# Keys of two wide attentions: split on ScalarE and VectorE, then turned by a DMA, where TensorE turned them

## The diff under test

The keys are scaled and split while the tokens still lie on the partitions, and the two 16-bit halves are then turned by a DMA:

- ScalarE's `keys_hi` reads the keys' bank, multiplies by the inverse root and writes the high half into a new tile `k16`, one instruction for each tile of keys. It stands at the end of the step in the first attention and before the probabilities in the second, and waits for the Newton steps.
- VectorE's `keys_low` makes the low half from the bank, the root and the high half, one instruction for each tile of keys. `kn` and the old `kT_lo` are gone. In the first attention it stands behind `maxima` and `add` of the next step, and a weight's low piece (`weights_low`) has moved there too, from the end of the step before. `values_low` is what is left of the old `keys`.
- SyncE's `turn_keys` turns both halves in one DMA (4 runs of 128 x 128 in the first attention, 2 in the second) into `kT`, which now holds two units. It stands in SyncE's order behind the probabilities of the step, ahead of the step's weight loads.
- TensorE's `turn_k` is gone. The scores wait for the DMA of their unit (`w_kturned`), and `project_kv` waits until the bank's keys and values have been split.

```diff
-        kn_pair = sb("kn", [2, 2 * P], F32)
-        kn = kn_pair[:, 0]
+        kn = sb("kn", [P], F32)
+        k16 = sb("k16", [2, 4 * P], F16)
...
-        kT_hi, kT_lo = sb("kT_hi", [4 * S], F16), sb("kT_lo", [4 * S], F16)
+        kT = sb("kT", [2, 4 * S], F16)
...
+            def turn_keys(n, u):
+
+                U = n * UNITS + u
+                runs = 2 * TILES[n]
+                sp.wait_ge(w_khi, U + 1)
+                sp.wait_ge(w_klo, U + 1)
+                if U >= 2:
+                    sp.wait_ge(w_scores, U - 1)
+                sp.dma_start_transpose(kT[:, u % 2, 0:runs * S].rearrange("p (r t) -> p r t", r=runs),
+                                       k16[:, u % 2, 0:runs * P]).then_inc(w_kturned[u % 2], 16)
+
             for n in range(2):
+                turn_keys(n, 0)
+                turn_keys(n, 1)
                 for s in range(UNITS):
                     turn_probs(n, s)
+                    if s < UNITS - 2:
+                        turn_keys(n, s + 2)
                     for k in wide_loads(n, s):
...
                 def scores(U, s):
-                    pe.wait_ge(w_klo, U + 1)
+                    pe.wait_ge(w_kturned[s % 2], 16 * (U // 2 + 1))
...
                 def project_kv(U, s):
                     b, sl = (s + 2) % B, (par_a + (s + 2) // B) % 2
+                    if s >= 0:
+                        pe.wait_ge(w_vlo, U + 1)
+                        pe.wait_ge(w_klo, U + 1)
...
                 def attend(U, s):
+                    pe.wait_ge(w_vlo, U)
...
-                    if s < UNITS - 1:
-                        turn_k(U, s)
...
+                def keys_hi(u, chain):
+
+                    act.wait_ge(w_vlo, n * UNITS + u + 1)
+                    act.wait_ge(w_newton, 3 * chain)
+                    if n or u >= 2:
+                        act.wait_ge(w_kturned[u % 2], 16 * ((n * UNITS + u) // 2))
+                    for j in range(tiles):
+                        op = act.activation(k16[:, u % 2, j * P:(j + 1) * P], kv_bank(u)[:, 2 * j * P:(2 * j + 1) * P], ACT.Copy,
+                                            scale=rms_r[:, (u - 2) % 8, 4 + j:5 + j])
+                    op.then_inc(w_khi, 1)
...
                         probs_hi()
-                        keys_T()
                         keys()
...
                     for k, p in wide_pieces(n, s):
                         high(k, p)
+                    if tiles == 2 and has_k:
+                        keys_hi(s + 2, chain)
...
                 def keys_low(s):
-                    dve.wait_ge(w_khi, n * UNITS + s + 2)
-                    dve.tensor_tensor(kT_lo[:, 0:width], kv_bank(s + 1)[:, 0:width], kT_hi[:, 0:width],
-                                      ALU.subtract).then_inc(w_klo, 1)
+                    dve.wait_ge(w_khi, n * UNITS + s + 3)
+                    for j in range(tiles):
+                        op = dve.scalar_tensor_tensor(k16[:, s % 2, (tiles + j) * P:(tiles + j + 1) * P],
+                                                      kv_bank(s)[:, 2 * j * P:(2 * j + 1) * P], rms_r[:, s % 8, 4 + j:5 + j],
+                                                      k16[:, s % 2, j * P:(j + 1) * P], ALU.mult, ALU.subtract)
+                    op.then_inc(w_klo, 1)
...
                     maxima()
                     if tiles == 2:
                         add()
+                        weights_low(s - 1)
+                        keys_turned_low(s - 1)
                         inverse()
                         out_lo()
                         probs_lo()
-                        keys_T_low()
                         means()
                         queries_low()
                         roots()
-                        weights_low(s)
```

More of the change, by code:

```diff
@@ L442, in build @@
             sem(n) for n in ("ln_aggr", "ln_est", "ln_act", "ln_newton", "ln_shift", "ln_norm", "ln_T", "ln_hi", "ln_lo"))
-        (w_kvproj, w_qproj, w_kT, w_sums, w_scores, w_attn, w_out) = (
-            sem("w_" + n) for n in ("kvproj", "qproj", "kT", "sums", "scores", "attn", "outp"))
+        (w_kvproj, w_qproj, w_sums, w_scores, w_attn, w_out) = (
+            sem("w_" + n) for n in ("kvproj", "qproj", "sums", "scores", "attn", "outp"))
         w_sqlo = sem("w_sqlo")
         w_turned_hi, w_turned = sem("w_turned_hi"), sem("w_turned")
+        w_kturned = [sem(f"w_kturned{i}") for i in range(2)]
         (w_exp, w_sqq, w_log, w_rms0, w_vhi, w_phi, w_qhi, w_khi, w_ohi) = (
@@ L972, in scores @@
                         mm = passes(bank[S0 + bk][:, at:at + width],
-                                    [(qh_hi[:, half, q], qh_lo[:, half, q], kT_hi[:, 0:width], kT_lo[:, 0:width])])
+                                    [(qh_hi[:, half, q], qh_lo[:, half, q], kT[:, s % 2, 0:width], kT[:, s % 2, width:2 * width])])
                     mm.then_inc(w_scores, 1)
@@ L1019, in project_q @@
                         mm.then_inc(w_qproj, 1)
[L1021 to L1025, removed]
                 def sum_q(U, s):
@@ L1515, in prologue @@
                     queries(3)
+                    keys_hi(0, n * CHAINS + 3)
                     query_root(2, 4)
-                    act.wait_ge(w_kT, U + 1)
-                    act.activation(kT_hi[:, 0:width], kv_bank(0)[:, 0:width], ACT.Copy).then_inc(w_khi, 1)
                     act.wait_ge(w_kvproj, U + 2)
@@ L1524, in prologue @@
                     query_root(3, 6)
+                    keys_hi(1, n * CHAINS + 5)
                     for k, p in wide_pieces(n, -1):
@@ L2074, in refine, with values_low @@
                     dve.wait_ge(w_newton, chain * 3)
-                def keys(s):
+                def values_low(s):
                     kv = kv_bank(s)[:, 0:tiles * 256].rearrange("p (j s) -> p j s", j=tiles)
-                    dve.tensor_tensor(kn_pair[:, s % 2, 0:width].rearrange("p (j d) -> p j d", j=tiles), kv[:, :, 0:P],
-                                      rms_r[:, s % 8, 4:nr].unsqueeze(2).broadcast_to([P, tiles, P]), ALU.mult)
                     v = (s + 2) % 4
@@ L2122, in prologue @@
                     mean_keys(-2)
+                    values_low(-2)
                     refine(-2, first + 3, 4, nr)
-                    keys(-2)
                     mean_q(2)
                     queries(3)
+                    keys_low(-2)
                     refine(-2, first + 4, 0, 4)
-                    keys_low(-1)
                     mean_keys(-1)
+                    values_low(-1)
                     refine(-1, first + 5, 4, nr)
-                    keys(-1)
                     mean_q(3)
@@ L2134, in prologue @@
                     refine(-1, first + 6, 0, 4)
-                    if n == 0:
-                        for k, p in wide_pieces(n, -1):
-                            low(k, p)
+                    if n == 1:
+                        keys_low(-1)
                 def step(s):
@@ L2221, in means @@
                             mean_k()
+                            values_low(s)
                     def roots():
@@ L2226, in roots @@
                             refine(s, chain, 0 if has_q else 4, nr if has_k else 4)
-                        if has_k:
-                            keys(s)
                     def weights_low(s):
```

13 lines of the change are left out of this document (4 added, 9 removed).

## What the kernel has to compute

```
kv = jnp.concatenate([context, latents], axis=1)
...
q = rms_norm(q, q_norm_w)
k = rms_norm(k, k_norm_w)
qg = q.reshape(bsz, KV_HEADS, groups, q_len, HEAD_DIM)
scale = 1.0 / np.sqrt(HEAD_DIM)
scores = jnp.einsum('bhgqd,bhkd->bhgqk', qg, k) * scale
probs = jax.nn.softmax(scores.astype(jnp.float32), axis=-1).astype(q.dtype)
out = jnp.einsum('bhgqk,bhkd->bhgqd', probs, v)
...
return out @ Wo
```

## Where the time went without the edit

| what | value |
|---|---|
| median of three runs | 2238.76 us |
| the profiled execution | 2241.83 us |
| its span | 2240.0 us |
| busy: TensorE (PE), VectorE (DVE), ScalarE (ACT) | 2048.7, 1636.6, 1317.0 us |
| granted TensorE clock, mean | 0.973 |
| chain that ended last | PE 52%, DVE 26%, ACT 13%, issue 6% |
| first wide attention | scores from 462.0 us to about 1174 us |
| second wide attention | scores from 1608.0 us to about 2125 us |

### Its profile

How to read it: one execution, slowest core, us unless ns; L and a number is a source line. 1 busy time by engine, 2 the same in 40 slices (tenths; PEclk the granted TensorE clock), 3 DMA queues, 4 the chain that set the end, 5 groups by cost and what they waited for, 6 DMA issues and landing times.

```text
span 2240.0 us, 40241 instructions
## 1 busy us (share of the span) xinstructions
PE 2048.7 (91%) x14386; PEld 1185.1 (53%) x14432; DVE 1636.6 (73%) x4203; ACT 1317.0 (59%) x3849; POOL 207.5 (9%) x211
## 2 busy tenths in 40 slices
PE   3887999989999999999985798999899999999888
PEld 2554444466666666666642555444455555555444
DVE  6676555777777777777767667756899999999873
ACT  3665212277777777777653566334688888887621
POOL 3664000000000000000000355000000000000010
PEclk8999999999999999999997999999999999999989
DMA  4000111123433343333331000111032332333200
GB/s 191 20 11 2 57 57 56 58 48 82 89 67 76 70 92 76 67 78 73 77 66 29 4 36 2 59 55 57 24 81 60 79 81 64 69 81 74 53 6 38
DMA packets 215511, 132.49 MB, mean 59 GB/s; under 512 B 206224, under 2 KB 206224, under 8 KB 207888
## 3 DMA queue, kind: packets, MB, share of 16 engines
q1 hardware_dynamic: 215312, 129.91, 23.2%
HBM read 77.44 MB, written 2.10 MB: 36 GB/s over the span
## 4 chain that ended last, share of the span: by engine, by line
PE 52%; DVE 26%; ACT 13%; issue 6%; POOL 1%; another core or an unknown queue 1%; DMA 0%; SPq 0%; ACTq 0%; DVEq 0%; POOLq 0%
PE bank L643 47%; ACT probs L1545 5%; DVE hid L2202 4%; ACT hid L1586 4%; DVE rawmax L2153 3%; DVE bd_lo L2091 2%; DVE wa_lo L1708 2%; DVE qT_lo L2088 2%; ACT oT_hi L1576 1%; PE bank L754 1%; DVE v_lo L2081 1%; DVE wo_lo L1708 1%; DVE kT_lo L2096 1%; DVE xnT_lo L1775 1%; PE bank L770 1%
## 5 line engine op out<-in xcount | busy, mean ns | idle before, releaser
L643 PE MATMUL bank<-xnT_hi,wa_hi 128*128 128x512 f16 x736 | 279.0, 379 | 4.9 <-PE bank L643 2.6
L643 PE MATMUL bank<-xnT_lo,wa_hi 128*128 128x512 f16 x736 | 279.1, 379 | 0.0
L643 PE MATMUL bank<-xnT_hi,wa_lo 128*128 128x512 f16 x736 | 279.0, 379 | 0.0
L1545 ACT ACTIVATE probs<-bank,negmax,rms_r 128x256 f32<-128x256 f32 x256 | 141.2, 561 | 214.3 <-DVE negmax L2158 214.3
L643 PE MATMUL bank<-wo_hi,oT_hi 128*128 128x512 f16 x576 | 222.4, 386 | 30.5 <-DVE oT_lo L2192 28.6
L2202 DVE SCALAR_TENSOR_TENSOR hid<-probs,inv_total,hid 128x256 f16<-128x256 f32 (+1 forms) x512 | 180.0, 414 | 81.2 <-ACT hid L1586 81.0
L643 PE MATMUL bank<-wo_lo,oT_hi 128*128 128x512 f16 x576 | 222.5, 386 | 0.0
L643 PE MATMUL bank<-wo_hi,oT_lo 128*128 128x512 f16 x576 | 222.3, 386 | 0.0
L643 PE MATMUL bank<-wa_hi,xnT_hi 128*128 128x512 f16 (+3 forms) x640 | 203.7, 324 | 5.3 <-DVE xnT_lo L1775 2.0
L643 PE MATMUL bank<-wa_lo,xnT_hi 128*128 128x512 f16 (+3 forms) x640 | 203.5, 323 | 0.0
L643 PE MATMUL bank<-wa_hi,xnT_lo 128*128 128x512 f16 (+3 forms) x640 | 203.4, 323 | 0.0
(11 more groups left out here) (266 smaller groups left out, 5049.2 us busy)
## 6 DMA issues: line engine op xcount, KB each, us to landing
raw<-in_w_qkv_dram SPq DMA_DIRECT2D x18, 1536.0 KB, 6.7
raw<-in_w_out_dram SPq DMA_DIRECT2D x18, 1024.0 KB, 5.2
raw<-in_w_ffn_dram SPq DMA_DIRECT2D x15, 1024.0 KB, 4.9
pT<-hid SPq DMA_TRANSPOSE x256, 3.1
raw<-in_w_ffn0d_dram SPq DMA_DIRECT2D x7, 512.0 KB, 3.5
x<-in_x_dram SPq DMA_DIRECT2D x4, 512.0 KB, 5.5
expert_b<-in_expert_b_dram SPq DMA_DIRECT2D x1, 2048.0 KB, 9.4
raw<-in_w_ffn3b_dram SPq DMA_DIRECT2D x2, 1024.0 KB, 5.2
```

What stands on the lines that cost most here:

```text
L643: mm = pe.matmul(dst, l, r, start=start and k == 0, stop=stop and k == n - 1)
L1545: op = act.activation(probs[:, par, h * width:(h + 1) * width], src, ACT.Exp, bias=negmax[:, par, h:h + 1], scale=scale, accum_out=total[: ...
```

## Expected

VectorE's loop with ScalarE bounds the first attention, TensorE the second. First attention's middle -29.7, start -6, end -4, second attention -6, loads +2: -43.7 us, so 2195.0 us; range 2184 to 2214.

## Measured

The edit saved 1.3% of the run time.

The changed kernel takes **2209.97 us** (median of four runs, 2205.61 to 2211.04) against 2238.37 us of the kernel before in four runs (2237.87 to 2238.91): a ratio of **0.9869 [0.9852, 0.9887]**, 28.4 us less. The forecast was 2195.0, in a range of 2184 to 2214. Cut at the first scores of certain units, the two spans compare like this.

A forecast was written before the change was run, and what follows sets the result against it.

The forecast's parts named there:

- Rival 1: First attention: VectorE's loop still bounds; at 10.9 us a step the middle saves 17 us instead of 30; 2213 us, chance 0.16.
- rival 2: Loads of both weights each delay `attend` and the keys by 1 us, 14 us for some 14 loads: 2207 us, chance 0.06.
- What bounds: First attention: loop of VectorE and ScalarE, 11.21 us a step against TensorE's 10.82; second attention: TensorE, 8.19 us a step.
- TensorE loses `turn_k`: TensorE's step shortens by 0.22 us to 10.60 in the first attention; the second's middle gains 6.1 us.
- VectorE's loop and the gap: First attention: loop falls from 11.21 to 9.8 us, 0.8 under TensorE's step; moved work fits the idle 1.76 us.
- The keys' DMA: Issued about 5 us into a first-attention step, landing at 7.5 to 8.1 of 10.6 us, in time: cost 0.
- Rival 3: First attention: keys' DMA lands too late; at 7 us after issue a step is 12.0 us: 2287 us, chance 0.05.
- The weight loads move ahead of the probabilities' DMAs.: First attention: probabilities land 1 to 3.1 us after a load, costing 0 to 1.3 us for seven loads; 2 us taken.
- Start and end: First attention: start -6 us (-2 to -9), its scores beginning 1.1 to 1.7 later; end -4 us (-3 to -5).
- The start of the second attention: Gains and loses as the first attention's start does, on a smaller scale: 0 us (-3 to +3).
- Between the attentions: Stretch from the first attention's unit 63 to the second attention: forecast difference 0 us.
- the sum of 43.7: Whole kernel: all terms together save 43.7 us, taking the median to 2195.0 us; chance 0.70.

The follow-up runs named there:

- experiment 5: Kernel with loads ahead of the keys' transpose in the first attention alone, its weight's low piece put back at the end of VectorE's step: 2195.93 us, 0.9796.
- experiment 1: Changed kernel with SyncE's weight loads put ahead of the keys' transpose in both attentions: 2219.38 us, 0.9902.
- experiment 4: Kernel before, with only the weight's low piece moved into the gap ahead of the inverse in the first attention; TensorE still turns the keys: 2218.02 us, 0.9897.
- experiment 6: Changed kernel with one more matmul of 128 x 512 in every unit's query projection, 0.216 us each: 2230.04 us.
- experiments 3: Changed kernel with the weight loads put ahead of the keys' transpose in the first attention alone: 2190.67 us, 0.9763 against the kernel before.

## Review

### Why the prediction came out as it did

The time lies in the range, but 15 us above the number, and by another case than the likeliest. The range held the measured time because it had been stretched to take in rivals 1 and 2. By its own steps:

- **What bounds.** Right. The kernel before waits for VectorE's loop in the first attention and for TensorE in the second (one matmul more: +0.9 and +11.9 us).
- **TensorE loses `turn_k`.** Right: steps of 10.60 to 10.61 us in the first attention and 8.01 in the second, and -4.9 us in its middle for a forecast of -6.1 (the steps with a handover of a weight, 8.58 us each, did not get shorter). The 2.1 us of handover in the first attention were read from a row that is of the second; the first had 0.3 us of it from 480 to 1100 us. That the middle still came out, 586.59 for 587, is partly luck: seven steps of 11.07 us for 10.61, 3.2 us in all, where the doubled row gave 4.
- **VectorE's loop and the gap.** Right. `keys_low` takes 0.60 us for the two, a little over its estimate of 0.34 to 0.56; 0.38 us of the gap is left, and 0.65 us of slack ahead of the maxima where 0.8 were forecast. Without loads in the way the middle saves 30.1 us (616.73 to 586.59) for a forecast of 29.7. Rival 1 is out: even with the weight's piece back at the end of the step the middle is only 0.9 us longer (experiment 5).
- **The keys' DMA.** Right: issued 4.84 us into its step (598.43 - 593.59, forecast "about 5 us") and landed in 2.4 us, the median, and 4.2 at most. Rival 3 does not occur in the middle of the changed kernel; it is what experiment 1 made in the second attention, with a load ahead of the keys.
- **"The weight loads move ahead of the probabilities' DMAs."** This is the step that failed, by its size: it took 2 us where the runs show 14.9 in the middle (601.52 - 586.59). The load itself came out as it was worked out, issued 6.1 us into a step for "about 6" and landed at 13.1 for "about 12.8". What was wrong is "between 1 and 3.1 us after the load": the two transposes landed 3.1 and 4.7 us after it, a whole transpose and then the second one, 1.6 us behind the first as in any step, and `attend` waits for both. Wrong too was that only the larger weight's loads count: eleven of the 14 loads between 480 and 1080 us made TensorE wait, five of them of the smaller weight. And a cost was not thought of at all, the low clock behind the two longest waits. This is rival 2, which had 0.06 and gave 2207: its 14 loads at 1 us are close to the 14.9 us of eleven steps, though the keys, which it had late as well, were not. The row for its price stood in the trace (6.8 us for a load, 3.1 for a transpose); I took the low end of my own bounds on a guess, where the order of the queue spoke for the high end; and seven loads at that end, 1.3 us each, would still have been only 9.
- **Start and end.** The start gave 5.3 us for a forecast of 6, but by luck. The scores of unit 0 stand 0.8 us earlier in the span because what lies ahead of them, which the change does not touch, was earlier in this execution: the attention's first matmul for the keys began at 448.85 us instead of 450.53, and between 447.57 and 450.53 in all the profiled kernels. From that matmul to the scores it is 11.5 us before and 12.4 after, 0.9 later for a forecast of 1.1 to 1.7. Units 0 to 4 gave 4.5 us for 7.3; without loads in the way they give 8.7 (49.69 to 40.99), since the step from unit 3 lost 4.1 us to a load. The end gave 6.5 us for 4 over units 59 to 63, of which the last step gives back 1.9, in which `attend` waits for the probabilities. TensorE's first matmul for the keys, before and after:

```profile
450.53 0.27 PE L643 MATMUL bank<-wa_hi,ctxT_hi 128*128 128x256 f16 x1
...
448.85 0.27 PE L659 MATMUL bank<-wa_hi,ctxT_hi 128*128 128x256 f16 x1
```

- **The start of the second attention.** Put at 0 (-3 to +3), measured -3.9. A row of the kernel before that the prediction did not use has the reason: the first scores of its unit 1 stood still for the keys, and with keys two units ahead they no longer do (0.55 us there now, for ScalarE's exponentials). Unit 1's scores in TensorE's timeline of the kernel before:

```profile
1617.90 0.23 PE L643 MATMUL bank<-kT_hi,bd_hi 128*128 128x128 f16 x1 [4.10 <-DVE kT_lo L2096]
```

- **Between the attentions.** The same code took 435.4 us before, 440.2 after, and between 435.5 and 442.0 in the other profiled kernels. 1.9 us are the wait just named. What the rest hangs on was not tried.

So the mechanism that the sum of 43.7 described was right, and its size nearly: with the loads out of the way the span is 48.8 us shorter and the time 2190.67, against a forecast of 2195.0. The two middles are close (-30.1 for -29.7, -4.9 for -6); the first steps of both attentions gave more than forecast (-8.7 for -7.3, -3.9 for 0), and stretches whose code did not change took 5.8 us more. What the change as written lost again is one term, the place of the loads in SyncE's order.

### What to carry to other kernels

When an issue is put into a queue ahead of others, its wait is put ahead of them too: read where everything behind it now starts, and what that start collides with. Here a load that nobody waits for was moved 6 us later by a wait for the keys, and so on top of the transposes that TensorE does wait for; the exchange of two lines in the first attention gave some 19 us (2209.97 to 2190.67; 23 if each is taken against the kernel before measured beside it). And when two edits shorten the same loop, try each alone: one of them, which needed no new DMA, gave most of what the change as written gave (experiment 4).

### What the runs showed of the hardware

- A transposing DMA of the probabilities that lands after 3.1 us by itself takes up to 8.5 us when it is issued behind a load of 1536 KB in its queue, and up to 7.5 us when the loads go through another queue. For the keys' transpose it is 2.4 us by itself and up to 7.7 us with the loads in another queue.
- SyncE can be held in the issue itself: 3.67 us for one transposing DMA instead of 1.23, while the load and another transpose were under way. Nothing was due behind it here.
- Of the eleven waits of TensorE in an otherwise full stretch of the changed kernel the two longest, 2.53 and 3.46 us, were followed by 3.4 us at a granted clock of 0.51 to 0.52, some 1.6 us lost each; the nine others, of up to 2.31 us, were not. The length of the wait alone does not settle it: in experiment 6 a wait of 2.01 us that ended at 698.83 us was followed by such a stretch (0.50), and another of 2.01 us that ended at 497.91 was not (1.00).
- Turning 128 x 128 keys on TensorE costs 0.11 us a transpose there, and a DMA of four of them 2.4 us; yet the DMA was the better place: the keys' part of the change is worth 26.6 us of span with the loads in order (experiments 3 and 4), 17 of them in the two middles, where TensorE was the bound and the queue had room. The Trainium skill, "VectorE: DVE Perf Modes", section "Rules for kernel authors", prefers TensorE for this; the durations here agree with that order, and the measured times say that the engine that sets the end decides.
